# A routed feed-forward kernel on one core: a middle order for groups 1 and 2, the second normalisation on ScalarE, and low halves of the weights that read the high halves from PSUM

### What does this kernel compute?

```python
# x, ctx: (64, 64, 256); HEADS 16; w_gate, w_up: (32, 256, 96); w_down: (32, 96, 256); TOP_K 8
x = x + tanh(g_xattn) * mha(layernorm(x), ctx, ctx)       # causal, scores / sqrt(16), f32
h = layernorm(x).reshape(4096, 256)
probs = softmax(h @ gate_w)                               # (4096, 32)
w, sel = top_k(probs, 8);  w = w / w.sum(-1)
# each expert takes its tokens in order, at most C = 2 * (4096 * 8 // 32) of them
y[e] = (silu(h[e] @ w_gate[e]) * (h[e] @ w_up[e])) @ w_down[e]
x = x + tanh(g_ffn) * scatter_add(w * y)
```

### What does the change do?

Group 0 keeps the early order. Groups 1 and 2 get a middle one: gated and picked as before, but weighed behind the next scores' maximum in the same step, and their halves made at the end of the step. The second normalisation's large operation moves from VectorE to ScalarE, with a small one for its bias on VectorE. The factor of the scores goes into the queries, and VectorE's reduction writes the negated maximum, so the operation behind it falls away. The maxima of the weights start at step 12 in place of 9. GpSimd takes the norms of tiles 2 to 4 and the spread of the values of tiles 0 to 3 from ScalarE. When the weights are split, TensorE copies the high half into PSUM, and VectorE makes the low half in two parts from there. At the start of the second block ScalarE issues 3 row loads in place of 6, SyncE the others.

```diff
-            EARLY = 3
-            MAX_PER_STEP = {k: 2 if k % 2 else (1 if k in (14, 18, 22, 26) else 0) for k in range(9, 28)}
-            MAX_OF = {k: range(sum(MAX_PER_STEP[i] for i in range(9, k)), sum(MAX_PER_STEP[i] for i in range(9, k + 1)))
-                      for k in MAX_PER_STEP}
+            FIRST_MAX = 12
+            EARLY, HALF = 1, 3
+            ON_POOL = (2, 3, 4)
+            VALUES_ON_POOL = 4
+            MAX_PER_STEP = {k: 2 if k % 2 else 1 for k in range(FIRST_MAX, 28)}
+            MAX_OF = {k: range(sum(MAX_PER_STEP[i] for i in range(FIRST_MAX, k)),
+                               sum(MAX_PER_STEP[i] for i in range(FIRST_MAX, k + 1))) for k in MAX_PER_STEP}
...
+                        sp.wait_ge(lo_done, 2 * (n - RINGW - 3 * NWP + 1))
...
+
+            def half_of(i, ap, c):
+                return ap[:, c] if i // NWP < 2 else ap[:, c * WPIECE * D // 2:(c + 1) * WPIECE * D // 2]
+
+            def split_keep(i, c):
+                if i // NWP < 2:
+                    return hi_ps[:, c, 0:WPIECE * INTER].rearrange("p (e i) -> p e i", e=WPIECE)
+                return hi_ps[0:INTER, c, 0:WPIECE * D // 2]
...
+                    def keep(i):
+                        pe.wait_ge(hi_made, i + 1)
+                        rows, dst = stage_shape(i), split_dst(i, 0)
+                        for c in range(2):
+                            wait(pe, lo_done, 2 * i - 1 + c)
+                            nc.tensor.matmul(split_keep(i, c), identh[0:rows, 0:rows], half_of(i, dst, c),
+                                             start=True, stop=True).then_inc(hi_done, 1)
...
                             turn_exp(k - 1, 0)
...
+                        soon = g is not None and g < HALF
+                        behind = late if late is not None and late >= HALF else None
+                        if soon:
                             turn_x(g)
                         if has(k - 1):
                             turn_exp(k - 1, 1)
-                        if early:
+                        if soon:
                             gate(g)
                         if has(k - 1):
                             values(k - 1)
-                        if early:
+                        if g == 0:
                             turn_marks(g)
                         if has(k + 1):
                             scores(k + 1)
-                        if early:
+                        if g == 0:
                             places(g)
+                        elif soon:
+                            turn_marks(g)
...
-                        if g is not None and not early:
+                        if g is not None and not soon:
                             gate(g)
+                        if soon and g > 0:
+                            places(g)
...
+                        for i in split_pieces(k):
+                            keep(i)
...
+                    for i in SPLIT_LAST:
+                        keep(i)
...
-                        nc.scalar.activation(qT[:, :, :], turn[:, 0:KT, :], ACT.Copy).then_inc(q_done, 1)
+                        nc.scalar.activation(qT[:, :, :], turn[:, 0:KT, :], ACT.Copy, scale=Q).then_inc(q_done, 1)
...
-                                                        bias=nmax[b][:, h:h + 1], scale=Q)
+                                                        bias=nmax[b][:, h:h + 1])
...
+                    def second_norm(g):
+                        act.wait_ge(rstd2_made, g + 1)
+                        wait(act, xt2_done, g)
+                        wait(act, xl_done, 2 * g)
+                        for t in range(2):
+                            nc.scalar.activation(xn2[t][:, :], xs[:, 2 * g + t, :], ACT.Identity, bias=nmr2[:, t:t + 1],
+                                                 scale=rstd2[:, t:t + 1]).then_inc(xn2_done, 1)
...
+                        for c in range(2):
+                            last = nc.scalar.activation(half_of(i, dst, c), half_of(i, src, c), ACT.Copy,
+                                                        scale=inv2[0:rows, i // NWP:i // NWP + 1])
+                        last.then_inc(hi_made, 1)
...
+                        if soon:
+                            second_norm(g)
...
+                        if g is not None and not soon:
+                            second_norm(g)
+                        if g == 0:
+                            high(0)
+                            high(1)
+                            gate_exps(0)
+                            marks(0)
+                        if has(k):
+                            exps(k)
+                        if soon and g > 0:
                             gate_exps(g)
                             marks(g)
-                        if has(k):
-                            exps(k)
-                        if k == 0:
-                            norm(2)
...
-                        if has(k):
+                        if k >= VALUES_ON_POOL and has(k):
                             spread_values(k)
...
-                        if g is not None and not early:
+                        if g:
                             high(2 * g)
                             high(2 * g + 1)
-                        if has(k + 3) and k != 1:
+                        if has(k + 3) and k + 3 not in ON_POOL:
                             norm(k + 3)
...
-                        dve.wait_ge(max_done, j + 1)
-                        nc.vector.tensor_scalar(nmax[b][:, :], smax[:, :], -Q, None, ALU.mult).then_inc(nmax_done, 1)
+                        nc.vector.tensor_reduce(nmax[b][:, :], sc[b][:, :, :], AX.X, ALU.max, negate=True).then_inc(nmax_done, 1)
...
-                        for t in range(2):
-                            j = 2 * g + t
-                            wait(dve, xt2_done, g)
-                            wait(dve, xh_done, j - 1)
-                            wait(dve, xl_done, j - 1)
-                            nc.vector.tensor_scalar(xn2[t][:, :], xs[:, j, :], mv2[:, t, 0:1], rstd2[:, t:t + 1],
-                                                    ALU.subtract, ALU.mult).then_inc(xn2_done, 1)
+                        nc.vector.scalar_tensor_tensor(nmr2[:, :], mv2[:, :, 0], -1.0, rstd2[:, :], ALU.mult, ALU.mult
+                                                       ).then_inc(rstd2_made, 1)
...
-                        dve.wait_ge(hi_done, i + 1)
...
-                        src, h, l = stage_src(i, b), split_dst(i, 0), split_dst(i, 1)
...
-                            for c in range(KT):
-                                last = nc.vector.scalar_tensor_tensor(l[:, c], src[:, c], inv2[0:rows, i // NWP:i // NWP + 1],
...
+                        src, l = stage_src(i, b), split_dst(i, 1)
+                        for c in range(2):
+                            dve.wait_ge(hi_done, 2 * i + c + 1)
+                            nc.vector.scalar_tensor_tensor(half_of(i, l, c), half_of(i, src, c),
+                                                           inv2[0:rows, i // NWP:i // NWP + 1], split_keep(i, c),
+                                                           ALU.mult, ALU.subtract).then_inc(lo_done, 1)
...
-                    nc.vector.memset(sc[0][:, :, :], MASKED / Q).then_inc(sc_set, 1)
-                    nc.vector.memset(sc[1][:, :, :], MASKED / Q).then_inc(sc_set, 1)
+                    nc.vector.memset(sc[0][:, :, :], MASKED).then_inc(sc_set, 1)
+                    nc.vector.memset(sc[1][:, :, :], MASKED).then_inc(sc_set, 1)
...
+                        if g == 0:
+                            low(0)
+                            low(1)
+                            weigh(0)
                         if has(k + 1):
                             mask_max(k + 1)
+                        if soon and g > 0:
+                            weigh(g)
                         if behind is not None:
                             weigh(behind)
                         if k == SHARE_AT:
                             share()
-                        if stats_of is not None and stats_of >= EARLY:
+                        if stats_of is not None and stats_of >= HALF:
                             second_stats(stats_of)
                         if k == SHARE_AT:
                             scales()
-                        if g is not None and not early:
+                        if g:
...
+                    def norm(j):
+                        pool.wait_ge(rstd_made, sum(1 for a, _ in LOADS if a <= j))
+                        wait(pool, tqk_done, j - 1)
+                        nc.gpsimd.tensor_scalar(xn[j % 2][:, :], xs[:, j, :], rstd[:, j:j + 1], nmr[:, j:j + 1],
+                                                ALU.mult, ALU.add).then_inc(xn_done, 1)
...
+                    def spread_values(j):
...
+                        for half in range(2):
+                            rows = slice(64 * half, 64 * half + 64)
+                            nc.gpsimd.tensor_copy(vpair[rows, :, :, half, 0:HD], src[rows, :, :, half, :]).then_inc(
```

(86 more changed lines are left out.)

### What did one profiled run look like?

How to read it: one execution, slowest core, us unless ns; L and a number is a source line. 1 busy time by engine, 2 the same in 40 slices (tenths; PEclk the granted TensorE clock), 3 DMA queues, 4 the chain that set the end, 5 groups by cost and what they waited for, 6 DMA issues and landing times.

```text
span 893.4 us, 27012 instructions
## 1 busy us (share of the span) xinstructions
PE 686.0 (77%) x7390; PEld 547.4 (61%) x7390; DVE 710.2 (79%) x2212; ACT 568.2 (64%) x1469; POOL 544.5 (61%) x586
## 2 busy tenths in 40 slices
PE   3876777786777724208999999999999999937776
PEld 2655666665666623006778787887877787725554
DVE  7777899999999848755888888888888888827776
ACT  5878987887788835355777777777777777710000
POOL 3067747777777767862777777677777777740000
PEclk9998555555555555557999999999999999969999
DMA  9645658876563376875777777777777777649997
GB/s 226 188 163 183 201 172 242 266 234 225 194 219 138 123 225 196 223 214 169 215 221 224 219 216 229 219 225 225 222 227 216 216 228 225 187 191 412 421 422 311
DMA packets 137741, 202.62 MB, mean 227 GB/s; under 512 B 50560, under 2 KB 114048, under 8 KB 133504
## 3 DMA queue, kind: packets, MB, share of 16 engines
q1 hardware_dynamic: 106016, 118.15, 45.0%
q0 software_dynamic: 26112, 77.63, 23.5%
q10 hardware_dynamic: 5472, 5.13, 1.7%
HBM read 114.07 MB, written 86.77 MB: 225 GB/s over the span
## 4 chain that ended last, share of the span: by engine, by line
PE 40%; DMA 8%; issue 3%; DVE 2%; POOL 1%; ACTq 1%; ACT 0%; DVEq 0%; SPq 0%; POOLq 0%
PE gu_ps L1102 18%; PE y_ps L1123 9%; DMA yl<-ytab 8%; PE xT_ps L1091 7%; PE hT_ps L1113 3%; PE y_ps L1149 2%; POOL ytab L1275 1%; ACTq L1181 0%; ACT hb L1171 0%; DVE yb L1237 0%; DVE hf L1222 0%; ACTq L1182 0%; DMA ytab<-yb,ids 0%; DVE yv L1257 0%; DVE xT L1204 0%
## 5 line engine op out<-in xcount | busy, mean ns | idle before, releaser
L1275 POOL DMA_INDIRECT ytab<-yb,ids x288 | 278.0, 965 | 116.5 <-issue 86.2
L1021 POOL DMA_INDIRECT xg<-xrow,slots x256 | 257.9, 1007 | 129.6 <-issue 72.5
L1102 PE MATMUL gu_ps<-wgu,xT 128*128 x1728 | 192.7, 249 | 9.6 <-issue 2.0
L1102 PEld LDWEIGHTS gu_ps<-wgu,xT 128*128 128x128 f16 x1728 | 129.1, 97 | 70.1 <-issue 47.8
L556 ACT ACTIVATE pr<-sc,nmax 128x64 f32<-128x64 f32 x512 | 125.3, 338 | 0.9 <-DVE nmax L695 0.9
L1123 PE MATMUL y_ps<-wdn,hT 96*128 x864 | 118.1, 272 | 0.1
L1091 PE MATMUL xT_ps<-identh,xt 128*128 128x128 f16 x1152 | 89.1, 221 | 35.2 <-DMA xt<-xg 35.2
L1171 ACT ACTIVATE hb<-hf,wfac 128x192 f16<-128x192 f32 x144 | 65.5, 455 | 70.0 <-DVE hf L1222 70.0
L1222 DVE SCALAR_TENSOR_TENSOR hf<-gu_ps,xt,sg 128x96 f32<-128x96 f32 x288 | 83.3, 314 | 21.3 <-issue 20.7
L1237 DVE COPY yb<-y_ps 128x512 f32<-128x512 f32 x144 | 98.5, 684 | 0.8 <-PE y_ps L1123 0.8
L1091 PEld LDWEIGHTS xT_ps<-identh,xt 128*128 128x128 f16 x1152 | 75.3, 99 | 36.1 <-DMA xt<-xg 36.1
(11 more groups left out here) (181 smaller groups left out, 1073.9 us busy)
## 6 DMA issues: line engine op xcount, KB each, us to landing
xt<-xg SPq DMA_DIRECT2D x282, 152.0 KB
yl<-ytab SPq DMA_DIRECT2D x32, 1024.0 KB, 9.1
cdup<-in_ctx_dram SPq DMA_DIRECT2D x64, 128.0 KB, 3.6
stage<-in_L_ffn_w_gate_dram SPq DMA_DIRECT2D x16, 384.0 KB, 5.3
stage<-in_L_ffn_w_up_dram SPq DMA_DIRECT2D x16, 384.0 KB, 4.4
stage<-in_L_ffn_w_down_dram SPq DMA_DIRECT2D x16, 384.0 KB, 4.9
xg<-zrow SPq DMA_DIRECT2D x32, 152.0 KB
ytab<-yb,ids POOLq DMA_INDIRECT x288
```

The lines of the kernel that those rows point to most:

```text
L1021: nc.gpsimd.indirect_dma_start(xg, bass.IndirectOffsetOnAxis(ap=slots[b][:, j % 2, c:c + 1], axis=0), xrow[:, j % XR, :], None).then_inc(s ...
L1102: last = nc.tensor.matmul(gu_ps[b][:, t * GU:(t + 1) * GU], xT[b][:, t, src + half, :], wgu[:, part, half, bass.ds(at, GU)], start=(i == 0 ...
L1275: nc.gpsimd.indirect_dma_start(ytab_all, bass.IndirectOffsetOnAxis(ap=ids[q % RI][:, t:t + 1], axis=0), yb[r][:, t, :], None).then_inc(yb_ ...
```

### How long did it take before?

| stretch, us | TensorE | VectorE | ScalarE | GpSimd | granted clock |
|---|---|---|---|---|---|
| 22 to 45 | 18.67 | 17.72 | 18.68 | 0.00 | 1.00 |
| 60 to 80 | 14.56 | 14.39 | 16.40 | 14.71 | 1.00 |
| 80 to 100 | 15.06 | 16.20 | 16.01 | 15.06 | 0.57 |
| 125 to 200 | 59.44 | 69.53 | 63.27 | 56.25 | 0.50 |
| 300 to 380 | 30.22 | 54.66 | 36.30 | 60.57 | 0.50 |
| 380 to 400 | 0.00 | 11.31 | 10.93 | 14.82 | 0.50 |
| 400 to 420 | 14.10 | 8.29 | 8.34 | 1.39 | 0.69 |

### What happened to the run time?

New time over old: 1.0163, so slower.

The kernel after takes 908.71 us (median, 907.98 to 910.37); the kernel before took 894.4 us beside it. The ratio is 1.0163, with a 95% interval of 1.0142 to 1.0185. The profiled execution has a span of 907.1 us against 893.4, 13.7 us more.

A forecast was written before the change was run, and what follows sets the result against it. The prediction took GpSimd's indirect transfers to set the end of the first block. It summed 2 us at the first slots, 5.5 up to group 3 and 2.5 in the second block to 10 us: 885.3 us, range 879.5 to 891.

The forecast's parts named there:

- GpSimd's indirect transfers, one in 1.27 us, set the end of the first block: First block: 256 transfers start 1.27 us apart, from 48.39 to 396.61 us, and GpSimd issuing them sets the end.
- After about 142 us, less work on VectorE or ScalarE only lengthens GpSimd's queue: First block: work saved on VectorE or ScalarE counts only up to the first slots and group 3's slots, not later.
- the sum has no cost of the normalisation on ScalarE behind group 3's slots: First block after group 3's slots: the forecast time includes no loss from ScalarE taking on the second normalisation.
- the way to the other side: ScalarE takes on 0.6 us a tile, steps go from 10.1 to 10.5 us, end near 897 us; chance of slower 0.06.
- 2 us at the first slots: Start of the first block, 22 to 45 us: relief of ScalarE and VectorE brings the first slots 2 us sooner.
- 5.5 us more up to group 3: First block up to group 3's slots: VectorE's shed work wins about 7 us, some given back, leaving 5.5 us.
- The copies through PSUM cost 0 us: Splitting of the weights, first block: low halves end before GpSimd does, so the copies count 0 us.
- 2.5 us at the start of the second block: Start of the second block: ScalarE's first copy waits behind six issues of about 1.04 us; three fewer give 2.5 us.
- The sum of 10 us: Whole kernel: gains of 2, 5.5 and 2.5 us, giving 885.3 us; faster by over 0.3% had a chance of 0.87.

### Why was the prediction wrong?

The prediction was 885.3 us; measured were 908.71. The main cause of the measured outcome is the move of the second normalisation to ScalarE, at a place where it waits for VectorE. Alone in the kernel before it takes the time from 893.71 to 918.14 us, and with it alone undone in the kernel after, the time falls from 908.71 to 887.65 us. With the copies through PSUM undone too the kernel took 883.46 us, against 894.67 for the kernel before in the same runs, so the rest of the change is worth 11 us.

- *GpSimd's indirect transfers, one in 1.27 us, set the end of the first block.* Right for the kernel before, where the last was issued at 396.61 us and the block ended at 399.7. It failed as a statement on the kernel after: its transfers were through by 402.96 us and the block ended at 417.5. The low halves of the weights had ended at 395.5 us before, 2 us ahead of the transfers, so there was a second path of nearly the same length. It hangs on the end of the steps, which came 18.7 us later, and the stretch behind the steps grew from 27.2 to 30.1 us.
- *After about 142 us, less work on VectorE or ScalarE only lengthens GpSimd's queue; the sum has no cost of the normalisation on ScalarE behind group 3's slots.* This is the step that failed. It counted busy time (63.27 of 75 us on ScalarE), which leaves room for 0.6 us more a tile, and did not count the wait that came along: 3.6 us a group (28.5 us over 8 groups from 120 to 300 us), ahead of 3.9 us of exponentials that were ready. A group took 22.4 us in place of 20.2. With the same work behind the exponentials the wait fell to 0.5 us in all over the same stretch, a group took 20.2 us again, and the kernel took 891.84 us. The prediction had named a slower ScalarE as the way to the other side, with steps of 10.5 us and an end near 897 us; the measured steps were 11.2 us, and most of the reason was the wait and not the work.
- *2 us at the first slots, with ScalarE nearly full and VectorE nearly without a gap from 22 to 45 us.* Measured were 1.0 us (47.39 against 48.39), and 2.2 and 1.3 us (46.22 and 47.09) in two kernels with the normalisation back on VectorE. VectorE's part was misread: it was busy 17.72 of those 23 us.
- *5.5 us more up to group 3.* Measured were 3.5 us more (115.74 against 120.20, less the 1.0), and 6.5 and 6.1 us more in the two kernels with the normalisation back on VectorE. The gain was there, and the six normalisations that VectorE was to shed are not its source, as it is larger with them back. No run separates the rest.
- *The copies through PSUM cost 0 us, as the low halves end in the transfers' shadow.* Wrong: with them the low halves are the last to end. With the wait on ScalarE gone they cost about 4 us (887.65 us with the copies, 883.46 without); beside that wait the second block started 6.6 us later with them (417.52 against 410.94 us), of which the median times show 2.0, too little to tell. They were priced at the end of the block, while they also hold TensorE in the last steps, where VectorE then waited 3.65 us for an attention in place of 0.64. They also shorten the transfers that were to cast the shadow: from 325 us on these took 10.2 us more than 0.96 us each before, and 0.6 after.
- *2.5 us at the start of the second block from three fewer issues on ScalarE.* The start itself came out near that: ScalarE's first copy came 4.8 us behind the start of the block in place of 6.9, and the first results left 15.9 us behind it in place of 18.6 (15.8 to 16.1 in four of the five kernels with three fewer issues; 18.5 in the fifth, where the first rows from DRAM took 4.84 us in place of 2.73). Over the whole block it is not told apart from scatter. From its start to the end of the span the kernel before took 493.7 us and the kernel after 489.6, but the five kernels with three fewer issues lie between 489.6 and 492.5 us, and one with all six, the kernel before with the normalisation moved, took 491.4.

The sum of 10 us is near the 11 us of the change without the move and the copies. It was made for the kernel with both, so that nearness does not bear it out; the move costs 21 us on top, the copies some 4 where they show.

The Trainium skill, Perfetto Trace Analysis, section Optimizing Scalar/DVE Operations, says that with a saturated VectorE "offloading some work to Scalar (or even GPSIMD) may make sense". VectorE was busy 69.53 of 75 us here, and the trace disagrees for this operation at this place: with it moved alone VectorE's busy time fell by 11.5 us (710.2 to 698.7) and the span rose by 20.9 us (893.4 to 914.3). The Trainium skill, Trainium Architecture — The Big Picture, section Inside one NeuronCore, states that each engine has its own instruction stream and that they synchronise only through semaphores. This trace agrees: the exponentials stood behind an instruction whose semaphore came 3.84 us later.

### What carries over to other kernels?

Before moving an operation to another engine, ask when its last input comes and what stands behind it in the new engine's order: it brings its wait along, and everything behind it waits too. If it has to move, put it behind work that is ready; here that alone was worth 16.9 us with the same instructions. And when one path is found to set the end, look for the next one: here it ended 2 us ahead of the first, so with the normalisation back on VectorE a gain of 19.8 us on GpSimd's transfers became 6.1 us at the end of the block.

### What did the runs show of the hardware?

- GpSimd's indirect transfers are held up while VectorE makes the low halves with both large inputs in SBUF, and are not with one of them in PSUM. In the kernel with the normalisation on VectorE and the low halves from SBUF, VectorE runs ten subtractions in a row, and the transfer that starts among them takes 5.42 us; in the kernel after, such a row of ten has transfers of 0.96 us beside it. VectorE's and GpSimd's rows in the one, then in the other:

```profile
361.64 5.36 DVE L850 SCALAR_TENSOR_TENSOR wgu<-stage,inv,wgu 128x384 f16<-128x384 f32 x10
362.42 5.42 POOL L1038 DMA_INDIRECT xg<-xrow,slots  x1 [0.30 <-issue]
```
```profile
389.29 6.23 DVE L865 SCALAR_TENSOR_TENSOR wgu<-stage,inv,s_ps 128x384 f16<-128x384 f32 x10
390.62 0.96 POOL L1050 DMA_INDIRECT xg<-xrow,slots  x1 [0.30 <-issue]
391.89 0.96 POOL L1050 DMA_INDIRECT xg<-xrow,slots  x1 [0.30 <-issue]
```

All four kernels that subtract from SBUF have one transfer of 5.39 to 5.42 us, and it ends 0.84 us after VectorE's row of ten; from 325 us on their transfers take 9.2 to 10.2 us more in all than 0.96 us each. In the three with PSUM it is 0.2 to 0.6 us, and none takes over 1.23 us. Two pairs of kernels differ only in this source, with the copies and ScalarE's one or two operations for a 96-row piece that go with it, one pair with the normalisation on each engine. Why VectorE's inputs do this is not shown by a run.
- VectorE's subtraction takes the same time with the high half in PSUM as in SBUF: 608 ns in the median against 607 ns for 128x384. In the 96-row pieces two parts of 512 columns take 741 ns each, where one part of 1024 took 1281 ns. So VectorE itself gained nothing from PSUM, and splitting the operation cost some 0.1 us a piece, by the 1.40 us of a pair.
- GpSimd did the early norms and spreads at ScalarE's price: a tile's values spread in 0.86 us against 0.85, one norm in 0.59 us against 0.60.
